# Adding the log-decay to attention scores on TensorE instead of VectorE

**Profile.** One profiled execution on the slowest core, in us unless ns is written; L12 is line 12 of the kernel. 1 busy time (PEld: TensorE's weight loads), 2 busy tenths in 40 slices (PEclk: granted clock), 3 DMA queues, 4 the chain that ended last, 5 costly groups with the idle time before them and its releaser, 6 DMA issues. The chain is left out here.

```text
span 3026.3 us, 51796 instructions
## 1 busy us (share of the span) xinstructions
PE 2531.6 (84%) x14694; PEld 1002.5 (33%) x14884; DVE 2078.2 (69%) x2915; ACT 1468.4 (49%) x2832; POOL 1935.8 (64%) x772
## 2 busy tenths in 40 slices
PE   8874488888888888888888888888888579999999
PEld 5541122222222222222222222222222146666665
DVE  5548688888888888888888888888884133333332
ACT  4440065656565565665665666565667422222211
POOL 3330188988898898898888888888899800111000
PEclk9995599999999999999999999999999879999999
DMA  6783101111111111111111111111100022211111
GB/s 201 236 243 96 46 24 52 35 45 37 50 52 31 43 38 50 38 47 45 35 48 38 46 52 31 43 39 48 52 13 11 30 71 69 68 59 56 55 56 42
DMA packets 189166, 179.23 MB, mean 59 GB/s; under 512 B 35136, under 2 KB 169664, under 8 KB 186560
## 3 DMA queue, kind: packets, MB, share of 16 engines
q1 hardware_dynamic: 188864, 175.57, 20.4%
HBM read 107.28 MB, written 67.63 MB: 58 GB/s over the span
## 5 line engine op out<-in xcount | busy, mean ns | idle before, releaser
L795 POOL TENSOR_TENSOR weights<-weights,decay_mul 128x1536 f32<-128x1536 f32 (+2 forms) x640 | 1805.8, 2853 | 385.5 <-ACT weights L771 384.3
L702 DVE TENSOR_REDUCE max_parts<-max_scores 128x2 f32<-128x1024 f32 (+3 forms) x1280 | 1315.5, 1060 | 250.6 <-PE max_scores L599 157.3
L771 ACT ACTIVATE weights<-scores 128x512 f32<-128x512 f32 (+3 forms) x1952 | 925.6, 513 | 923.1 <-PE scores L666 545.1
L666 PE MATMUL scores<-q_slots,k_slots 98*128 98x512 bf16 (+7 forms) x2370 | 708.2, 353 | 242.8 <-DVE weights L724 190.6
L641 PE MATMUL attended<-weights,v_heads 128*32 128x512 f32 (+3 forms) x5120 | 612.9, 551 | 14.4 <-POOL weights L795 13.6
L599 PE MATMUL max_scores<-k_slots,q_slots 64*128 64x512 bf16 (+3 forms) x2560 | 457.8, 368 | 168.7 <-DVE max_parts L702 114.4
L666 PEld LDWEIGHTS scores<-q_slots,k_slots 128*128 128x128 bf16 (+1 forms) x2560 | 211.3, 98 | 954.7 <-DVE weights L724 369.5
L724 DVE TENSOR_TENSOR weights<-scores,decay_add 128x512 f32<-128x512 f32 x608 | 402.6, 684 | 116.8 <-PE scores L666 79.0
L912 POOL TENSOR_TENSOR x_in<-x_in,bias_o 128x256 f32<-128x256 f32 x64 | 57.4, 930 | 504.3 <-DMA x_in<-L_attn_x 504.3
L761 ACT ACTIVATE weights<-weights 128x512 f32<-128x512 f32 (+1 forms) x448 | 351.2, 784 | 0.0
L599 PEld LDWEIGHTS max_scores<-k_slots,q_slots 64*128 64x128 bf16 x2560 | 116.8, 93 | 454.4 <-DVE max_parts L702 244.3
(11 more groups left out here) (66 smaller groups left out, 1267.0 us busy)
## 6 DMA issues: line engine op xcount, KB each, us to landing
q_slots<-q_pieces SPq DMA_DIRECT2D x768, 32.0 KB, 1.8
k_slots<-k_pieces SPq DMA_DIRECT2D x768, 32.0 KB, 1.8
v_ones<-v_tok SPq DMA_DIRECT2D x64, 256.0 KB, 3.2
v_heads<-v_ones SPq DMA_DIRECT2D x16, 1024.0 KB, 5.9
attn_rows<-out_rows SPq DMA_DIRECT2D x64, 256.0 KB, 2.5
q_pieces<-piece SPq DMA_DIRECT2D x64, 192.0 KB, 4.1
k_pieces<-piece SPq DMA_DIRECT2D x64, 192.0 KB, 3.3
x_tok<-L_attn_x SPq DMA_DIRECT2D x16, 512.0 KB, 5.2
```

The costliest lines, as they stand in the source:

```text
L666: last = nc.tensor.matmul(S[bank][:, c:TG], KA[parity][0:SCORE_ROWS[e], at, j * P:(j + 1) * P], QA[parity][0:SCORE_ROWS[e], q, at, c:TG], ...
L702: nc.vector.tensor_reduce(mpart[:, q, c, first:first + 9:8], M[n % 2][:, :, 0:width], mybir.AxisListType.X, ALU.max).then_inc(max_read, 1)
L771: nc.scalar.activation(W[:, s % PS, h, c:TG], S[bank][:, c:TG], ACT.Exp, scale=SCORE_SCALE).then_inc(exp_done, 1)
L795: nc.gpsimd.tensor_tensor(w, w, table(mul_t, s, heads), ALU.mult).then_inc(weighted, 1)
```

**Starting point.**

| what | before |
| --- | --- |
| time, median of 3 (lowest to highest) | 3033.0 us (3028.62 to 3038.2) |
| the profiled execution: time, span | 3028.12 us, 3026.3 us |
| TensorE (PE) busy | 2531.6 us, 84% |
| VectorE (DVE) busy | 2078.2 us, 69% |
| GpSimd (POOL) busy | 1935.8 us, 64% |
| ScalarE (ACT) busy | 1468.4 us, 49% |
| DVE, adds of the log-decay (L724) | 402.6 us, 608 of 684 ns |
| DVE, reductions of the maxima (L702) | 1315.5 us, 1280 of 1060 ns |
| POOL, multiplications by the decay (L795) | 1805.8 us, 640 of 2853 ns |
| ACT, exponentials from a bank (L771) | 925.6 us, 1952 of 513 ns |
| ACT, late exponentials (L761) | 351.2 us, 448 of 784 ns |

**Reference program.**

```python
B, N, D, H, DK = 4, 2048, 256, 16, 16
def attention(x):                          # x: (4, 2048, 256), after layernorm
    Q, K, V = (heads(x @ W + b) for W, b in ((Wq, bq), (Wk, bk), (Wv, bv)))
    s = einsum('bhnd,bhmd->bhnm', Q, K) / sqrt(16)
    delta = i - j                          # row i, column j
    s = s + where(j > i, -inf, where(delta > 0, -0.25 * log(max(delta, 1)), 0))
    return merge(softmax(s) @ V) @ Wo + bo
x = x + attention(layernorm(x))
h = layernorm(x)
x = x + (silu(h @ wg.T) * (h @ wu.T)) @ wd.T   # 256 -> 768 -> 256, int32 weights / 127
```

**Modification.** Before, 28 wide steps of an item have one head that VectorE adds and 10 of them a second one, 38 heads per item. After, VectorE adds none. In each of the 28 wide steps one head, and in 14 of them a second one, 42 heads per item, gets its log-decay by three more matmuls of 512 columns into the bank that holds its scores: the identity times three bfloat16 pieces whose sum is the float32 table. ScalarE then exponentiates that bank directly, as for the other heads. GpSimd multiplies the remaining two or three heads of a wide step, which now come first in the step's order, and waits only for their exponentials. The product with V waits for all exponentials of the step. The three pieces are made once, ahead of the first item. The plan of the maxima follows from the same constants and is spread evenly over the steps.

```diff
@@ -45,7 +45,8 @@
 CUT = 17
 LAG = 5
 PS = 8
-TWO_ADDED = 10
+ADD_STEPS = ()
+SUM_STEPS = (28, 14)
 UNIT_START = 150
 ADD_START = 150
 
@@ -69,20 +70,26 @@
     return P * max(0, j - 4 * q)
 
 
-def added_heads():
-
-    full = [s for s in range(NS) if STEPS[s][1] < 4 * STEPS[s][0]]
-    two = {full[(2 * i + 1) * len(full) // (2 * TWO_ADDED)] for i in range(TWO_ADDED)}
-    return [2 if s in two else 1 if s in full or STEPS[s][1] == 4 * STEPS[s][0] else 0 for s in range(NS)]
-
-
-ADDED = added_heads()
+def spread(steps, n):
+
+    return {steps[(2 * i + 1) * len(steps) // (2 * n)] for i in range(n)} if n else set()
+
+
+WIDE = [s for s in range(NS) if first_column(s) == 0]
+SUMMED = [sum(s in spread(WIDE, n) for n in SUM_STEPS) for s in range(NS)]
+ADDED = [sum(s in spread(WIDE, n) for n in ADD_STEPS) for s in range(NS)]
+
+
+def pool_heads(s):
+
+
+    return HG - ADDED[s] - SUMMED[s]
 
 
 def score_order(s):
 
-    n = ADDED[s]
-    return list(range(HG - n, HG)) + list(range(HG - n))
+    n = pool_heads(s) + SUMMED[s]
+    return list(range(n, HG)) + list(range(n))
 
 
 def added_before(s, place=0):
@@ -418,6 +425,7 @@
         V = [sb(f"v_heads{i}", [P, KT, HG, VC]) for i in range(2)]
         mul_t = sb("decay_mul", [P, N])
         add_t = sb("decay_add", [P, N])
+        sum_t = sb("decay_sum", [P, PIECES, N], BF16)
         ident = sb("ident_b", [P, P])
         identb = sb("ident_bf", [P, P], BF16)
         mask_in = [sb(f"mask_f{i}", [P, P]) for i in range(2)]
@@ -434,6 +442,10 @@
         tables = sem("tables")
         decay_loaded = sem("decay_loaded")
         add_loaded = sem("add_loaded")
+        sum_high = sem("sum_high")
+        sum_rest = sem("sum_rest")
+        sum_middle = sem("sum_middle")
+        sum_ready = sem("sum_ready")
         zeros_set = sem("zeros_set")
         ones_set = sem("ones_set")
         ident_set = sem("ident_set")
@@ -636,6 +648,8 @@
                 pe.wait_ge(weighted, count(turn, parity, NS, s + 1))
                 if ADDED[s]:
                     pe.wait_ge(late_exp, count(turn, parity, lates, late(s) + 1))
+                if SUMMED[s]:
+                    pe.wait_ge(exp_done, count(turn, parity, exps, exps_before(s + 1)))
                 c = first_column(s)
                 for h in range(HG):
                     last = nc.tensor.matmul(O[VC * h:VC * (h + 1), c:TG], V[parity][:, j, h, :],
@@ -662,9 +676,16 @@
                     bank, reuse = score_bank(parity, HG * s + place)
                     free_bank(turn, parity, HG * s + place, reuse)
                     e, at = h % 2, 2 * (h % 2) + h // 2
-                    masked = j >= 4 * q and place >= ADDED[s]
+                    masked = j >= 4 * q and h < pool_heads(s)
+                    summed = place >= HG - SUMMED[s]
                     last = nc.tensor.matmul(S[bank][:, c:TG], KA[parity][0:SCORE_ROWS[e], at, j * P:(j + 1) * P],
-                                            QA[parity][0:SCORE_ROWS[e], q, at, c:TG], start=True, stop=not masked)
+                                            QA[parity][0:SCORE_ROWS[e], q, at, c:TG], start=True,
+                                            stop=not (masked or summed))
+                    if summed:
+                        x = TG * q + c - P * j
+                        for w in range(PIECES):
+                            last = nc.tensor.matmul(S[bank][:, c:TG], identb[:], sum_t[:, w, x:x + TG - c],
+                                                    start=False, stop=(w == PIECES - 1))
                     if masked:
                         last = nc.tensor.matmul(S[bank][:, c:c + P], identb[:], mask[0][:], start=False, stop=True)
                     last.then_inc(scores_ready, 1)
@@ -679,6 +700,7 @@
             for place in range(2 * NS):
                 maxima(0, -1, place)
             pe.wait_ge(ones_set, 2)
+            pe.wait_ge(sum_ready, 1)
             run(pe, slot)
             for s in range(NS - LAG, NS):
                 pv(NG // 2 - 1, 1, s)
@@ -780,6 +802,11 @@
                 if exists(*at) and ADDED[t]:
                     late_exps(*at, t)
 
+            act.wait_ge(add_loaded, 16)
+            nc.scalar.activation(sum_t[:, 0, :], add_t[:], ACT.Copy).then_inc(sum_high, 1)
+            act.wait_ge(sum_rest, 1)
+            nc.scalar.activation(sum_t[:, 1, :], W[:, 0, :, :].rearrange("p h n -> p (h n)"), ACT.Copy
+                                 ).then_inc(sum_middle, 1)
             run(act, slot)
             if ADDED[NS - 1]:
                 late_exps(NG // 2 - 1, 1, NS - 1)
@@ -788,12 +815,17 @@
         @block.gpsimd
         def _(pool):
             def slot(turn, parity, s):
-                heads = HG - ADDED[s]
+                heads = pool_heads(s)
                 c = first_column(s)
-                pool.wait_ge(exp_done, count(turn, parity, exps, exps_before(s + 1)))
+                pool.wait_ge(exp_done, count(turn, parity, exps, exps_before(s, ADDED[s] + heads)))
                 w = W[:, s % PS, 0:heads, c:TG]
                 nc.gpsimd.tensor_tensor(w, w, table(mul_t, s, heads), ALU.mult).then_inc(weighted, 1)
 
+            rest = W[:, 0, :, :].rearrange("p h n -> p (h n)")
+            pool.wait_ge(sum_high, 1)
+            nc.gpsimd.tensor_tensor(rest, add_t[:], sum_t[:, 0, :], ALU.subtract).then_inc(sum_rest, 1)
+            pool.wait_ge(sum_middle, 1)
+            nc.gpsimd.tensor_tensor(sum_t[:, 2, :], rest, sum_t[:, 1, :], ALU.subtract).then_inc(sum_ready, 1)
             pool.wait_ge(decay_loaded, 16)
             run(pool, slot)
```

**Estimate beforehand.** The prediction took TensorE to bound attention: 103 us per item plus 28 for the matmuls, 131 against 128, so 16 x 3 = 48 us more and 3080 us in all, range 2995 to 3155.

**Effect.** Run time went up by 4.4%.

The kernel became slower: 3165.2 us, the median of 4 runs (3163.7 to 3168.3), against 3031.8 us for the kernel before, also of 4 runs, a ratio of 1.0439 with a 95% interval of 1.0419 to 1.0458. The profiled execution has a span of 3166.5 us against 3026.3.

The account below looks back on a forecast made before the run.

Parts of the forecast that it names:

- TensorE becomes the limit: In attention, TensorE needs about 131 us per item against the 128 that the whole item takes before the change.
- The price of one matmul: On TensorE in attention, each added matmul of 512 columns costs 0.22 us, so 126 cost 28 us per item.
- What TensorE needs without them: In attention, TensorE's 108 us busy per item, less 5 us of overlapped tails, leaves about 103 before the added matmuls.
- it would never idle: In attention, an item lasts just TensorE's 131 us of work, with no idle time added.
- tails of records: In TensorE's 108 us busy per attention item, 5 us stand in front of waits and dense work would overlap them.
- The base: TensorE's work per attention item without the added matmuls, taken as about 103 us.
- the predicted 48: Attention grows by 3 us in each of 16 items, 48 us more in all.
- 81 us per item: In attention, VectorE loses 38 adds of 684 ns, 26 us per item, and falls to some 81 us.
- 112 - 4.4: In attention, GpSimd's 112 us busy per item less 4.4 us gained in multiplications; the prediction wrote about 109.
- The rival way: TensorE's tails and gaps in attention close to 92 us, items take some 121, kernel 2920 us; chance of faster 0.22.
- VectorE's relief: In attention, 38 VectorE adds per item, 26 us, go away, and with them the waits for VectorE.

**Why the kernel became slower, and why the prediction was right in direction and too low in size.**

**The main cause.** The three identity matmuls per head cost TensorE more than the rest of the change gave. The changed kernel without them took 2766 us and with them 3165: the matmuls cost 399 us. The rest of the change, VectorE out of the path of the scores and GpSimd with four head-multiplications fewer per item, gained 268 us, from 3034 to 2766; the new order of the heads and the new spread of the maxima are in that figure too, and no run separates them. What was measured is the sum, 131 us slower. The matmuls put into the kernel before, with VectorE still adding, cost 306 us by themselves (3340 us). So the route is good and its payment too dear: 126 matmuls of 0.217 us are 27 us of TensorE in an item that took 129 us in all.

**That TensorE becomes the limit: right, and shown.** TensorE went from 84 to 97% busy, and with none, one, three and four matmuls per head the kernel took 2766, 2889, 3165 and 3295 us, 122 to 138 us for each matmul that TensorE alone would hold for 146.

**The price of one matmul: right.** The prediction took 0.22 us for one more matmul from three scores in a row, 0.83 us against 0.39 for one; the identity matmuls start 0.217 us apart. The Trainium skill, in "TensorE: Matmul & The Clock Gate", section "Back-to-back issue gap", gives 216 ns for an isolated gap of 512 columns, which the trace agrees with, and 131 ns for a sustained stream, which it does not: dense streams here hold 0.217 us. By the 131 ns the matmuls would have been 16.5 us per item, an estimate from that page.

**What TensorE needs without them, and that it would never idle: the step that failed.** The prediction took 108 us of busy time per item, subtracted 5 us for tails of records that dense work would overlap, added 28 us for the matmuls, and let an item last just these 103 + 28 = 131 us. The mechanism was right; two terms of this sum were mis-sized. Twelve items of the changed kernel took 138.7 us each, and the 7.7 us more are made up as follows.

- The base was not 103. With the matmuls left out TensorE was busy for 107.8 us per item, 4.8 us more than the prediction allowed. In the kernel before it was 108.3, so in the records next to nothing closed up. That comparison is loose by some us: the trace of the kernel before has 2370 score matmuls for 2560 loads of their weights, 12 records too few per item, and at 0.22 us each they would hide up to 2.6 us of work (an estimate). At most some 3 us can have closed up, not 5.
- The matmuls added 26.8 us of busy time, from 107.8 to 134.6, where the prediction had 28: 1.2 us less.
- TensorE idled for 4.2 us per item, where the prediction put nothing and gave no reason. In the waits of these twelve items 1.9 us of it have no releaser that the profile shows, mostly where the program's loop over two items turns, 1.3 wait for VectorE's maxima and 0.7 for ScalarE.

The items that hold this turn of the loop were about 6 us longer than the others, which took 135.5 us; in one of them TensorE also ran for about 7 us at a granted clock of 0.54. With the matmuls left out such an item had a mean granted clock of 0.97 and one without the turn 1.00, so a part of the 107.8 us is work at the slower clock.

Over 16 items, 7.7 us are 123 us more than the predicted 48. The attention stage grew by 138 us and not by these 171, mainly because an item of before took 129.1 and not 128 us, and because the last item, without maxima, took 109.2 us after and 112.3 before. The time ended at 3165 us where 3080 had been said, above the range, which went to 3155.

Two smaller figures were off without weight, since neither engine became the limit. VectorE was to fall to 81 us per item and fell to 86.6. For GpSimd the prediction's own terms, 112 - 4.4, give 107.6 and not the 109 that it wrote; measured were 108.5.

**The rival way, that the gaps close down to 92 us and the kernel takes 2920: wrong.** Without any identity matmul TensorE was busy for 107.8 us per item; the hope would have needed records to overlap by 16 us more.

**What VectorE's relief is worth: seen, but not sized.** The prediction said that the waits for VectorE go away, and they did: 90.9 us in 1000 for a score bank before, none after. It did not say what that would be worth if TensorE had room. The run without the matmuls says it for the rest of the change as a whole: 112.2 us per item instead of 129.1, with TensorE and GpSimd both 96% busy. My expectation for that run, 116 to 120 us, was too careful as well: it lay 6 to 10% above the 109 us of the fuller engine, and the run shows 4% above 108.

**What to carry to other kernels.**

Before work is moved to an engine, add what it will hold that engine for to the engine's busy time in the stage, and compare with the length of the stage, not with the idle share: 108.3 + 27.3 = 135.6 us against 129.1 settled the sign here. Do not subtract tails from busy time on the hope that denser work overlaps them, and add a few per cent of idle to an engine that becomes the limit (3% here, 4.2 of 138.7 us). A move can be two changes at once, a good one and a dear one: the same route with one matmul per head took 2889 us, 4.8% faster than before, so the number of pieces, not the route, is what decides here (with one piece the decay of these heads is coarser).

**What the runs showed of the hardware that was not expected.**

Two engines in a pipeline of several steps of buffering can both be nearly full: TensorE 383.7 and GpSimd 384.9 us busy of 400, with the three matmuls left out. In the kernel before they reached 337 and 353, and there TensorE's largest wait was for VectorE to free a score bank, 90.9 us of 1000.

A few us of standing went with a slower clock. In the changed kernel TensorE stood for 2.60 and 2.23 us within 6 us, and from 697 to 704 us the granted clock was 0.54, against 1.00 from 660 to 690 us; eight products with V, which otherwise take 1.00 us from their start to the next score, took 1.87 there. That the standing caused the fall was not tested.

TensorE's distance from one matmul to the next depended on what followed. From a score of 512 columns to an identity matmul it was 0.22 us (1512.38 to 1512.60 in the kernel after), from such a score to a pair of maxima on 64 rows 0.32 (1515.05 to 1515.37 in the kernel before). The Trainium skill says in "TensorEngine Tiling (Array Packing)", section "Key Properties", that changing the tiling mode drains the engine; the 0.10 us more here agree with that, but no run changed the modes alone, so that this is their cause was only argued.
